# Alignment layer: the path followed by register loads from tables of leaving columns instead of a backward wave

### Which function is being tuned?

```python
x = x + tanh(g_xattn[2]) * _L2_xattn_ref(ctx_1024, _layernorm(x))

def _align_one(small, large):            # small 154 x 256, large 1024 x 256
    D = _pairwise_euclidean(small, large)
    R = _dtw_cost(D)                     # R[i,j] = D[i,j] + min(R[i-1,j], R[i,j-1], R[i-1,j-1])
    i_idx, j_idx, valid = _backtrack(R, T_small, T_large)
    contrib = small[i_idx] * valid[:, None]
    return zeros((T_large, d)).at[j_idx].add(contrib)

# _backtrack, one step from (T1-1, T2-1) to the origin; the first minimum wins
choice = argmin(stack([cd, cu, cl]))     # diagonal, up, left
ni = where(choice <= 1, i - 1, i)
nj = where((choice == 0) | (choice == 2), j - 1, j)
```

### Which lines change?

The backward wave, its preparation and GpSimd's copies of the marks go. GpSimd's differences now go into a ring (t_ND), ScalarE takes their signs (t_SG, bf16) eight steps at a time during the forward pass, and the signs are stored by steps and loaded by rows into the place of XN: 128 rows of each batch, and both batches' 26 last rows together. For each such set VectorE makes a table with one scan: for row l and column j, the column in which the path leaves row l when it enters it at j. ScalarE (batch 0) and GpSimd (batch 1) then follow the path from the last row to the first: copy the column number of the current row into HC, load the table's entry at [row, column] into a register, and use it for the next row. The loads and copies are unrolled, 153 steps. VectorE recovers each row's column from HC by a product with the identity and a sum, compares it with the column numbers, and marks with a reversed scan the stretch that the path covers. The forward pass has 169 steps instead of 176, and GpSimd clears t_CD in five parts after VectorE's scaling of CT (C2) instead of at the start.

```diff
+            sections = [(0, 32), (32, 64), (64, 96), (96, P), (P, 160), (160, NSTEP - 1)]
+            sign_steps = [(0, 48), (48, 80), (80, 112), (112, 144), (144, 160), (160, NSTEP)]
+            sign_rows = [(0, 32), (32, 64), (64, 96), (96, P), (P, 144), (144, L)]
...
+                signs = [by_row[0:rows, i * 2 * S:(i + 1) * 2 * S].rearrange("p (k i w) -> p k i w", k=NC, i=2) for i, rows in ((0, P), (1, P), (2, 32 + TAIL))]
+                left = [flat_cost[0:rows, i * (S + 1):(i + 1) * (S + 1)] for i, rows in ((0, P), (1, P), (2, 32 + TAIL))]
+                to_column = [flat_cost[0:rows, i * (S + 1):(i + 1) * (S + 1)].bitcast(I32) for i, rows in ((3, P), (4, P), (5, 32 + TAIL))]
+                V = flat_cost[:, 6 * (S + 1):6 * (S + 1) + S]
+                HC = flat_cost[:, 7200:7200 + B * L].rearrange("p (b l) -> p b l", b=B)
...
+                def chase(eng, copy, b):
+
+                    eng.wait_ge(table_made, at(table_made, 1))
+                    copy(HC[:, b, L - 1:L], column[:, S:S + 1])
+                    e = eng.value_load(to_column[2][32 * b + TAIL - 1:32 * b + TAIL, S:S + 1])
+                    for l in reversed(range(L - 1)):
+                        ins = copy(HC[:, b, l:l + 1], column[:, bass.ds(e, 1)])
+                        if l == P:
+                            ins.then_inc(tail_chased, 1)
+                        if l == P - 1:
+                            eng.wait_ge(table_made, at(table_made, 2 + b))
+                        if l >= P:
+                            e = eng.value_load(to_column[2][32 * b + l - P:32 * b + l - P + 1, bass.ds(e, 1)])
+                        elif l:
+                            e = eng.value_load(to_column[b][l:l + 1, bass.ds(e, 1)])
+                    ins.then_inc(chased, 1)
...
+                            act.wait_ge(cleared, at(cleared, g + 1))
...
+                        nc.scalar.copy(by_row[0:32, 4 * S:6 * S].rearrange("p (i n) -> p i n", n=512),
+                                       ones[0:32, :].unsqueeze(1).broadcast_to([32, 4, 512])).then_inc(tail_cleared, 1)
+                        for s0, s1 in sections:
+                            with act.Fori(0, (s1 - s0) // 8) as t:
+                                act.wait_ge(row_free, at(row_free, t * 8 + (3 + s0 + 8)))
+                                nc.scalar.activation(SG[:, bass.ds(t * 8 + s0, 8), :, :].rearrange("p s i w -> p (s i w)"),
+                                                     ND[:, bass.ds(t * 8 + s0 % 32, 8), :, :].rearrange("p s i w -> p (s i w)"),
+                                                     ACT.Sign).then_inc(sign_made, 1)
+                        act.wait_ge(row_free, at(row_free, 3 + NSTEP))
+                        nc.scalar.activation(SG[:, NSTEP - 1, :, :].rearrange("p i w -> p (i w)"),
+                                             ND[:, 8, :, :].rearrange("p i w -> p (i w)"), ACT.Sign).then_inc(sign_made, 1)
+                        chase(act, nc.scalar.copy, 0)
...
+                        for g, ((s0, s1), (lo, hi)) in enumerate(zip(sign_steps, sign_rows)):
+                            sp.wait_ge(sign_made, at(sign_made, -(-s1 // 8)))
                             for b in range(B):
-                                sp.dma_start(path_by_step[b, :, s0:s1, :], member_of[32 * b + 1:32 * b + 1 + NC, s0:s1, :]).then_inc(path_stored[g], 16)
-                            sp.wait_ge(path_stored[g], at(path_stored[g], 32))
+                                sp.dma_start(signs_of_step[b, :, s0:s1, :], SG[32 * b + 1:32 * b + 1 + NC, s0:s1, :, :].rearrange("p s i w -> p s (i w)")).then_inc(signs_stored[g], 16)
+                            sp.wait_ge(signs_stored[g], at(signs_stored[g], 32))
...
+                                to = signs[b][lo:hi] if g < 4 else signs[2][32 * b + lo - P:32 * b + hi - P]
+                                sp.dma_start(to.rearrange("p k i w -> p k (i w)"), signs_of_row[b, lo:hi, :, :]).then_inc(signs_by_row[g // 4], 16)
+                        sp.wait_ge(member_made, at(member_made, 1))
+                        for b in range(B):
+                            for i in range(3):
+                                sp.dma_start(path_tail[i * TAIL:(i + 1) * TAIL, b * S:(b + 1) * S], tail_members[32 * b:32 * b + TAIL, :]).then_inc(path_in, 16)
...
-                        dve.wait_ge(row_free, at(row_free, 3 + NF))
-                        nc.vector.tensor_scalar(NL[:, :, 1:W + 1], NL[:, :, 1:W + 1], 0.0, None, ALU.is_ge)
-                        nc.vector.tensor_scalar(CC[:, :, :], CC[:, :, :], 0.0, 2.0, ALU.is_gt, ALU.mult).then_inc(dve_step, 1)
-                        dve.wait_ge(dve_step, at(dve_step, step.next()))
-                        nc.vector.scalar_tensor_tensor(CC[:, :, :], CC[:, :, :], -1.0, NL[:, :, 1:W + 1], ALU.add, ALU.mult).then_inc(dve_step, 1)
-                        dve.wait_ge(dve_step, at(dve_step, step.next()))
-
-                        nc.vector.stream_shuffle(NL[:, 0:NF - 1, 0], NL[:, 1:NF, W], up)
...
-                        def back(m, s, slot):
-
-                            nl = NL[:, bass.ds(s, 1), :].rearrange("p s w -> p (s w)")
-                            c = CC[:, bass.ds(s, 1), :].rearrange("p s w -> p (s w)")
-                            dve.wait_ge(membership_kept, at(membership_kept, m + 1))
-                            nc.vector.tensor_tensor_scan(Z[:, slot, 0, 1:W + 1], nl[:, 0:W], seed[:, :], Z[:, slot, 0, 0:1],
-                                                         ALU.is_lt, ALU.max).then_inc(member, 1)
-                            dve.wait_ge(member, at(member, m + 1))
-                            nc.vector.tensor_tensor(Z[:, slot, 1, 1:W + 1], Z[:, slot, 0, 1:W + 1], c, ALU.mult).then_inc(dve_step, 1)
-                            dve.wait_ge(dve_step, at(dve_step, step.next()))
-                            nc.vector.scalar_tensor_tensor(seed[:, :], Z[:, slot, 1, 0:W], -1.0, Z[:, slot, 1, 1:W + 1], ALU.mult, ALU.max)
-                            nc.vector.stream_shuffle(Z[:, (slot + 1) % 4, :, 0], Z[:, slot, :, W], up).then_inc(dve_step, 1)
...
+                        row(NSTEP - 1, 0, 3)
+
+                        def tables(i):
+
+                            rows = (P, P, 32 + TAIL)[i]
+                            by_chunk = V[0:rows, :].rearrange("p (k w) -> p k w", w=W)
+                            nc.vector.memset(left[i][:, S:S + 1], 0.0)
+                            nc.vector.memset(to_column[i][:, 0:1], 0)
+                            nc.vector.tensor_scalar(left[i][:, 0:S].rearrange("p (k w) -> p k w", w=W), signs[i][:, :, 0, :], 0.0, None, ALU.is_lt)
+                            nc.vector.scalar_tensor_tensor(by_chunk, signs[i][:, :, 1, :], 0.0, column[0:rows, 0:S].rearrange("p (k w) -> p k w", w=W),
+                                                           ALU.is_gt, ALU.add).then_inc(dve_step, 1)
+                            dve.wait_ge(dve_step, at(dve_step, step.next()))
+                            nc.vector.scalar_tensor_tensor(by_chunk, signs[i][:, :, 0, :], 0.0, by_chunk, ALU.is_ge, ALU.mult).then_inc(dve_step, 1)
+                            dve.wait_ge(dve_step, at(dve_step, step.next()))
+                            nc.vector.tensor_tensor_scan(to_column[i][:, 1:S + 1], left[i][:, 0:S], V[0:rows, :], 0.0, ALU.mult, ALU.add).then_inc(table_made, 1)
+
+                        def members(i, rows, entries, to, done):
+
+                            lo, hi = rows
+                            nc.vector.tensor_tensor(own_row[lo:hi, 0:hi - lo], entries, ident[lo:hi, lo:hi], ALU.mult).then_inc(dve_step, 1)
+                            dve.wait_ge(dve_step, at(dve_step, step.next()))
+                            nc.vector.reduce_sum(ec[lo:hi, 0:1], own_row[lo:hi, 0:hi - lo], axis=AX_X).then_inc(dve_step, 1)
+                            dve.wait_ge(dve_step, at(dve_step, step.next()))
+                            nc.vector.tensor_scalar(V[lo:hi, :], column[lo:hi, 1:S + 1], ec[lo:hi, 0:1], None, ALU.is_equal).then_inc(dve_step, 1)
+                            dve.wait_ge(dve_step, at(dve_step, step.next()))
+                            ins = nc.vector.tensor_tensor_scan(to[:, ::-1], left[i][lo:hi, 1:S + 1][:, ::-1], V[lo:hi, :][:, ::-1], 0.0, ALU.mult, ALU.max)
+                            if done:
+                                ins.then_inc(member_made, 1)
+
+                        dve.wait_ge(column_in, at(column_in, 16))
+                        dve.wait_ge(signs_by_row[1], at(signs_by_row[1], 16 * 4))
+                        tables(2)
+                        dve.wait_ge(signs_by_row[0], at(signs_by_row[0], 16 * 8))
+                        dve.wait_ge(table_made, at(table_made, 1))
+                        tables(0)
+                        dve.wait_ge(table_made, at(table_made, 2))
+                        tables(1)
+                        dve.wait_ge(table_made, at(table_made, 3))
+                        dve.wait_ge(tail_chased, at(tail_chased, 2))
```

(162 more changed lines are left out.)

11 lines of the change are left out of this document (removed).

### What does the profiler show before the change?

One profiled execution on the slowest core, in us unless ns is written; L12 is line 12 of the kernel. 1 busy time (PEld: TensorE's weight loads), 2 busy tenths in 40 slices (PEclk: granted clock), 3 DMA queues, 4 the chain that ended last, 5 costly groups with the idle time before them and its releaser, 6 DMA issues. The chain is left out here.

```text
span 2929.9 us, 41463 instructions
## 1 busy us (share of the span) xinstructions
PE 1961.9 (67%) x12717; PEld 1411.5 (48%) x12717; DVE 1313.8 (45%) x4233; ACT 792.1 (27%) x2275; POOL 718.0 (25%) x1265
## 2 busy tenths in 40 slices
PE   4974999869968788886275400000369994998696
PEld 3334999734544344445165200000359994454696
DVE  2664111155655766663613566766521113365211
ACT  2521111105733466662010200000011111375132
POOL 0220222114520022220032455122012220354021
PEclk8985999968988899997588755555579997699698
DMA  4113999610002322211076200000169994000496
GB/s 137 29 29 128 364 326 325 230 46 8 14 10 70 93 44 48 43 27 54 22 270 217 39 0 0 0 10 7 58 232 337 326 324 134 2 16 20 158 347 209
DMA packets 247217, 348.38 MB, mean 119 GB/s; under 512 B 35843, under 2 KB 199076, under 8 KB 246405
## 3 DMA queue, kind: packets, MB, share of 16 engines
q1 hardware_dynamic: 227973, 309.11, 32.5%
q0 software_dynamic: 18784, 36.08, 3.6%
q10 hardware_dynamic: 320, 1.44, 0.3%
HBM read 289.32 MB, written 46.53 MB: 115 GB/s over the span
## 5 line engine op out<-in xcount | busy, mean ns | idle before, releaser
L1065 PEld LDWEIGHTS banks<-e_xt,w 128*128 128x128 f32 x3488 | 415.7, 195 | 7.5 <-issue 1.7
L1065 PE MATMUL banks<-e_xt,w 128*128 128x128 f32 x3488 | 416.3, 278 | 1.4 <-DMA w<-in_L_ffn_w_dram 1.4
L1078 PE MATMUL banks<-w,XN 128*128 128x256 f32 x1744 | 398.6, 381 | 0.0
L1078 PEld LDWEIGHTS banks<-w,XN 128*128 128x128 f32 x1744 | 324.2, 191 | 39.8
L2270 PE MATMUL banks<-t_CRP,XT 128*128 128x256 bf16 x48 | 8.7, 308 | 418.0 <-DMA XT<-dtw_path 418.0
L1117 ACT ACTIVATE XN<-banks 128x512 f32<-128x512 f32 x180 | 107.6, 598 | 659.1 <-PE banks L1065 659.1
L1038 POOL DMA_INDIRECT expert_results<-XN,dest x121 | 119.1, 984 | 592.5 <-DVE XN L1156 485.6
L1898 DVE TENSOR_REDUCE s_part_max<-banks 128x1 f32<-128x512 f32 (+1 forms) x320 | 190.8, 634 | 103.3 <-PE banks L1834 58.0
L1034 POOL DMA_INDIRECT XN<-expert_rows,source x121 | 117.6, 972 | 391.3 <-POOLq L761 221.8
L2270 PEld LDWEIGHTS banks<-t_CRP,XT 128*128 128x128 bf16 x48 | 5.2, 110 | 420.1 <-DMA XT<-dtw_path 418.9
L1939 ACT ACTIVATE s_PT<-banks 128x512 f32<-128x512 f32 (+3 forms) x384 | 174.0, 491 | 122.5 <-PE banks L1857 103.7
(11 more groups left out here) (420 smaller groups left out, 3754.9 us busy)
## 6 DMA issues: line engine op xcount, KB each, us to landing
w<-in_L_ffn_w_dram SPq DMA_DIRECT2D x156, 1024.0 KB, 7.4
w<-in_L_ffn_W_dram SPq DMA_DIRECT2D x38, 1024.0 KB, 7.9
w<-in_L_ffn_w_dram SPq DMA_DIRECT2D x48, 512.0 KB, 4.3
expert_rows<-XN SPq DMA_DIRECT2D x5, 2048.0 KB, 8.2
XN<-expert_results SPq DMA_DIRECT2D x16, 512.0 KB, 6.5
XT<-expert_results SPq DMA_DIRECT2D x12, 512.0 KB, 8.1
s_QS<-q_parts SPq DMA_DIRECT2D x96, 64.0 KB, 3.0
s_KS<-k_parts SPq DMA_DIRECT2D x96, 64.0 KB, 3.1
```

Source lines behind the costliest of these rows:

```text
L1065: ins = nc.tensor.matmul(ps[:, H_OUT + par * 2 + f // 4, f % 4 * P:(f % 4 + 1) * P], w1[:, u, k, f * P:(f + 1) * P], xt[:, par, k, :], sta ...
L1078: ins = nc.tensor.matmul(ps[:, Y_OUT[par], 0:D], hT[:, par, f, :], w2[:, u, f, :], start=(f == 0), stop=(f == fc - 1))
```

### How long did it take before?

| | |
|---|---|
| median of 3 runs | 2925.76 us (2923.89 to 2932.76) |
| profiled execution | 2931.68 us, span 2929.9 us |
| granted TensorE clock, mean | 0.816 |
| PE busy | 1961.9 us (67%) |
| DVE busy | 1313.8 us (45%) |
| ACT busy | 792.1 us (27%) |
| POOL busy | 718.0 us (25%) |
| idle of PE before the path product (L2270) | 418.0 us |
| idle of POOL before its copies of the marks (L2397), until VectorE's scan | 203.3 us in 169 waits |

### What was expected?

One dependent chain, with TensorE idle, was taken to set the alignment's end: its stretch from last forward scan to matmul falls from 256 to 162 us, 94 saved, plus 14 in front, 108; 2925.8 − 108 = 2818 us, range 2768 to 2862.

### Did it help?

Run time went down by 4.5%.

The changed kernel takes 2794.82 us (median of 4 runs, 2790.31 to 2800.26) against 2927.46 us for the kernel before (4 runs): 132.6 us less, ratio 0.9546, 95% interval 0.9523 to 0.9569.

What follows compares the result with a forecast made beforehand.

Steps and rivals of the forecast that it cites:

- the front: Start of the alignment and forward pass: 7 fewer steps save 6.7 us, context scaling no longer overlapping the clearing 7; 14 together.
- a step of register load, copy and computed addresses: Path following: 153 dependent steps at 0.95 us each, 145 us; called the uncertain term.
- the starting price: Path following: load, address arithmetic and start of a transfer fit in 0.76 us on the sync queue, basis for the step.
- the copy and a second address: Path following: a copy and second computed address raise the step from 0.76 to 0.95 us.
- The strongest way to slower: Path following: each load awaits the previous copy plus a memory turn, 1.8 us a step, 275 us, 2948 us; slower 0.04.
- Signs, first table, marks: Between last forward scan and matmul, around the path following: signs out and back 6 us, first table 6, marks of batch 0 5.
- the bound from a 64-element scan: First table's scan: 5.5 us if it went like 64 elements in 344 ns, against the 2 to 3 us put down.

### Why was the prediction right, with its largest term too high?

**Main cause.** 113.6 of the 128.9 us that the alignment became shorter come from putting register loads in the place of the backward wave. The wave took 1.333 us a step over 169 steps, plus about 25 us of preparation on VectorE; the new path takes 6.5 us for the signs, 5.5 for the first table, 125.8 for 153 dependent steps of 0.822 us and 4.2 for the marks. With only the front of the change in the kernel before, that kernel took 2910.4 us instead of 2925.3, and its wave kept 1.332 us a step; the rest of the way to 2794.8 is the replacement.

**The sum, and the step that was mis-sized.** 2818 us was forecast, 2794.8 measured. The forecast took 0.95 us for a step of register load, copy and computed addresses, 145 us for all. It measured 0.822 us, 125.8 us: 19 of the 23 us of error. The mis-sized part is the starting price: two transfers on the sync queue lay 0.76 us apart with a load between them, and all of that was taken for the load and its arithmetic, though it also held the start of a transfer. With the copies left out of the path following, load and address arithmetic took 0.644 us a step on GpSimd, the slower engine: 0.12 less, which is nearly all of the error of 0.13. The 0.19 us added for the copy and a second address was nearly right: 0.178 us is what the copies add on GpSimd. That 0.76 us is also what a whole step took on ScalarE between its few longer ones, copy included, is chance. These rows of the trace show what a step is made of; they are the parts of one step on ScalarE's queue between 1901.1 and 1901.95 us (durations min/median/max in ns, first and last start):

```profile
L2240 ACTq FUSED_REGOPS  x3: 46/46/152, 1901.1 to 1901.8; - x3
...
L2240 ACT COPY t_CD<-XT x2: 191/191/191, 1901.2 to 1901.9; 128x1 f32 x2
...
L2240 ACTq SEQ_ASSERT  x1: 18/18/18, 1901.8 to 1901.8; - x1
```
```profile
L2248 ACTq FUSED_REGOPS  x1: 46/46/46, 1901.2 to 1901.2; - x1
...
L2248 ACTq TENSOR_LOAD <-t_CD x1: 284/284/284, 1901.3 to 1901.3; - x1
```

The copy runs on the engine from 1901.16 to 1901.35 and the next load begins at 1901.3: the queue does not wait for the copy. On GpSimd one copy was held up for 1.86 us, and three loads began meanwhile, 0.8 us apart as elsewhere (rows in the last section). Of the step's 0.76 us, 0.28 are the load, 0.24 register arithmetic (FUSED_REGOPS, 46 + 152 + 46 ns), 0.04 two bound checks (SEQ_ASSERT), and some 0.2 no record covers. Without the copies a step took 0.644 us instead of 0.822 on GpSimd; with each load made twice it took 1.387. So load and address arithmetic make nearly four fifths of the step, and the copy adds its own dispatch and address, not its time on the engine.

**The strongest way to slower** was that each load waits for the copy before it and costs a full memory turn, about 1.8 us a step. It did not happen: the median load took 0.28 us on ScalarE and 0.30 on GpSimd, the longest of rows 1 to 127 0.49, and it began while the copy ran. No run shows a turn of 1.8 us. The Trainium skill, DMA: Bandwidth & Descriptors, section "Latency and other measured facts", puts the floor of a `tensor_load` at about 600 ns. The 283 ns of this case's loads from on-chip memory are under half of it, and the measurement decides.

**The front.** 14 us were forecast; the changed kernel shows 14.5 (33.4 to 27.0 us ahead of the first forward step, 167.5 to 159.4 in the forward pass), and the front alone in the kernel before saved 14.9. Its reason held only in part. The forecast said that the scaling of the context would be quick since it no longer overlaps the clearing; with the clearing put back beside it, still in five parts, the scaling took 2.10 us, ended before ScalarE's 3.7 us of squares, and the kernel took 2797.8 us, the same within the spread of the runs. One clearing of 9.48 us beside the scaling had been the trouble.

**Signs, first table, marks.** 17 us were forecast (6, 6 and 5), 16.2 measured. The table's scan over 1,024 elements took 2.28 us, within the 2 to 3 put down for it; the bound from a 64-element scan, 5.5 us, was far off.

### What carries over to other kernels?

Where one dependent scalar decision follows another, price a step by what one unit of the chain costs on the queue, not by its engine time: a register load with a computed address is 0.63 to 0.64 us a step here, 0.82 with a copy beside it, a chain of four small VectorE instructions with three semaphore turns 1.33 us. Copies hung beside such a chain are cheap (0.15 to 0.18 us a step; one that was held up for 1.86 us delayed no load), and second loads with an address calculation of their own are not (0.55 us). Cut a long clearing on GpSimd into pieces when VectorE has a short instruction on the critical path beside it.

### What did the runs show of the hardware?

**A VectorE and a GpSimd instruction can hold each other up for a whole instruction.** The same scaling of 128x616 elements took 9.78 us beside one clearing of 9.48, 2.10 us beside five of which the first took 1.80, and 0.48 us with none running. The first two in the timelines, each behind the clearing that started just before it:

```profile
1628.38 9.48 POOL L2370 MEMSET t_CD<- 64x11264 f32 x1 [36.19 <-POOLq L357]
1628.42 9.78 DVE L2302 TENSOR_SCALAR t_CC<-CT 128x616 f32<-128x616 f32 x1 [2.42 <-PEq L357]
```
```profile
1627.04 1.80 POOL L2431 MEMSET t_CD<- 64x2048 f32 x1 [36.60 <-POOLq L361]
1627.08 2.10 DVE L2349 TENSOR_SCALAR t_CC<-CT 128x616 f32<-128x616 f32 x1 [2.41 <-PEq L361]
```

The Trainium skill, SBUF — State Buffer, section "SBUF: two separate sides", describes a pair of ports that the two engines share as an exclusive lock: whichever starts first has it for the whole instruction. On VectorE's side this concerns instructions in a mode that uses both ports and, against a GpSimd instruction that reads SBUF, those with two inputs from SBUF. These three times agree with it, though no trace shows in which mode the scaling ran; the held-up copy below agrees with it too. It does not follow that every pair of small instructions costs such a wait: in the forward pass VectorE's scans ran among GpSimd's subtractions of 0.28 to 0.36 us and took 0.348 us at the median, 0.46 at most.

The other way round a copy of one element a partition on GpSimd was held up, and the path following lost nothing by it. From the timeline of the kernel after, and the loads on GpSimd's queue between 1848.75 and 1850.6:

```profile
1848.31 2.28 DVE L2402 TENSOR_TENSOR_SCAN t_CD<-t_CD 26x1024 bf16<-26x1024 f32 x1
1848.71 1.86 POOL L2240 COPY t_CD<-XT 128x1 f32 x1 [0.39 <-issue]
```
```profile
L2248 POOLq TENSOR_LOAD <-t_CD x3: 297/298/303, 1848.8 to 1850.4; - x3
```

The copy began 0.4 us into VectorE's scan and lasted until the scan ended (1850.6), 1.86 us instead of 0.18. The three loads began 0.8 us apart all the same, and the copies that had piled up followed at once. ScalarE's copies beside the same scans stayed at 0.19 us.

**Single steps of a chain of register loads are longer, on both engines.** The path following took some 3 us more than its usual steps would: 125.8 us against 122.4 (153 of 0.80) on GpSimd, and 119.6 against 116.3 (153 of 0.76) on ScalarE, where no copy was held up. Much of it lies in steps that are some 0.3 us longer, one every 14 to 15 us on either engine, as from the first to the second of these copies on ScalarE (1.04 us):

```profile
1901.93 0.19 ACT L2240 COPY t_CD<-XT 128x1 f32 x1 [0.57 <-issue]
1902.97 0.19 ACT L2240 COPY t_CD<-XT 128x1 f32 x1 [0.85 <-issue]
```

What lengthens them no run shows.

**An added register load cost more than the load.** 0.565 us on GpSimd and 0.550 on ScalarE for 0.29 and 0.28 of recorded load. The difference is a second piece of register arithmetic of 0.15 us, a bound check of 0.02 and time that no record covers.
